# A low-rank side path on four column groups of the matmul array, contracted over 128 rows

## What was changed

The weight a is laid out in blocks of 32 columns (16 used, 16 zero). Each of the eight xa matmuls goes to one of four 32-column groups of the array by `tile_position`, two per group, so that four partial sums stand in PSUM at partitions 0, 32, 64 and 96. VectorE moves all 128 partitions to xaT and adds a column that is one in row 16 and zero elsewhere, which gives the row for the bias. b stands four times in B4, at rows 0, 32, 64 and 96, the bias in row 16, all else zero, and the closing matmuls contract over 128 rows. The staging tile of B4 is cleared by a VectorE memset in the first stage, and b is loaded four times.

```diff
+    one16_h = nc.inline_tensor((np.arange(128)[:, None] == 16).astype(np.float32), "one16_h").ap()
-        with nc.sbuf_tensor("fbst", [17, 1024], F32) as fbst:
+        with nc.sbuf_tensor("fbst", [128, 1024], F32) as fbst:
...
-        a_bf = sb("a_bf", 128, BF16)
-        B17 = sb("B17", 1024, BF16, 17)
-        xaT = sb("xaT", 256, BF16, 17)
+        a_bf = sb("a_bf", 256, BF16)
+        identf = over("identf", 128, F32)
+        B4 = sb("B4", 1024, BF16)
+        xaT = sb("xaT", 256, BF16)
+        one16 = sb("one16", 1, F32)
...
             for dc in range(8):
-                mm = t.matmul(out=X0[0:16, 0:128], lhsT=a_bf[:, dc * 16:(dc + 1) * 16],
-                              rhs=h2T[:, o + dc * 128:o + (dc + 1) * 128], start=(dc == 0), stop=(dc == 7))
+                q = 32 * (dc % 4)
+                mm = t.matmul(out=X0[q:q + 32, 0:128], lhsT=a_bf[:, dc * 32:(dc + 1) * 32],
+                              rhs=h2T[:, o + dc * 128:o + (dc + 1) * 128], start=(dc < 4), stop=(dc >= 4),
+                              tile_position=(0, q))
...
-                mm = t.matmul(out=F[:, hh * 512:(hh + 1) * 512], lhsT=xaT[0:17, (i % 2) * 128:(i % 2 + 1) * 128],
-                              rhs=B17[0:17, hh * 512:(hh + 1) * 512], start=False, stop=True)
+                mm = t.matmul(out=F[:, hh * 512:(hh + 1) * 512], lhsT=xaT[:, (i % 2) * 128:(i % 2 + 1) * 128],
+                              rhs=B4[:, hh * 512:(hh + 1) * 512], start=False, stop=True)
...
-            v.memset(xaT[:], 1.0).then_inc(bias_d, 1)
+            v.memset(a_bf[:], 0.0).then_inc(bias_d, 1)
...
-                    v.tensor_copy(out=a_bf[:], in_=a_f[:]).then_inc(bias_d, 1)
+                    v.tensor_copy(out=a_bf.ap().rearrange("p (dc r) -> p dc r", r=32)[:, :, 0:16],
+                                  in_=a_f.ap().rearrange("p (dc r) -> p dc r", r=16)).then_inc(bias_d, 1)
...
             v.tensor_scalar_mul(out=g0[:], in0=S0[:, 0:9], scalar1=1.0 / 32.0).then_inc(gc_ev, 1)
+            v.memset(fbst[:], 0.0).then_inc(fz_d, 1)
...
-            v.tensor_scalar_mul(out=B17[:], in0=fbst[:], scalar1=fq[0:17, 16:17]).then_inc(fw_d, 1)
+            v.tensor_scalar_mul(out=B4[:], in0=fbst[:], scalar1=fq[:, 16:17]).then_inc(fw_d, 1)
...
-            v.tensor_copy(out=xaT[0:16, (i % 2) * 128:(i % 2 + 1) * 128],
-                          in_=X0[0:16, 0:128]).then_inc(xa_ev, 1)
+            v.tensor_scalar_add(out=xaT[:, (i % 2) * 128:(i % 2 + 1) * 128], in0=X0[:, 0:128],
+                                scalar1=one16[:]).then_inc(xa_ev, 1)
...
-                sp.wait_ge(u_ev, 1)
-                sp.dma_start(out=fbst[0:16, :], in_=fb_h).then_inc(fb_ld, 16)
+                sp.wait_ge(fz_d, 1)
+                for q in range(4):
+                    sp.dma_start(out=fbst[32 * q:32 * q + 16, :], in_=fb_h).then_inc(fb_ld, 16)
```

More of the change, by code:

```diff
@@ L159, in build_nc @@
         xr = sb("xr", 4 * 1024, F32)
-        identf = sb("identf", 128, F32)
         mask = sb("mask", 128, F32)
-        a_bf = sb("a_bf", 128, BF16)
-        B17 = sb("B17", 1024, BF16, 17)
-        xaT = sb("xaT", 256, BF16, 17)
+        a_bf = sb("a_bf", 256, BF16)
[3 more added lines that the diff above has]
+        one16 = sb("one16", 1, F32)
         cq = sb("cq", 64, F32)
@@ L198, in build_nc @@
         vs_st = [sem(f"vs_st{i}") for i in range(8)]
-        fm_d, fq_d, fs_d, fw_d = (sem(n) for n in ("fm_d", "fq_d", "fs_d", "fw_d"))
+        fm_d, fq_d, fs_d, fw_d, fz_d = (sem(n) for n in ("fm_d", "fq_d", "fs_d", "fw_d", "fz_d"))
         gq_ld = [sem(f"gq_ld{i}") for i in range(3)]
@@ L432, in vector_prog @@
                 if k == 2:
-                    v.wait_ge(cst_ld, 16 * 6)
-                    v.tensor_copy(out=a_bf[:], in_=a_f[:]).then_inc(bias_d, 1)
+                    v.wait_ge(cst_ld, 16 * 7)
+                    v.wait_ge(bias_d, 1)
+                    v.tensor_copy(out=a_bf.ap().rearrange("p (dc r) -> p dc r", r=32)[:, :, 0:16],
+                                  in_=a_f.ap().rearrange("p (dc r) -> p dc r", r=16)).then_inc(bias_d, 1)
                     v.tensor_copy(out=bqb[:], in_=bcol[:, 0:8]).then_inc(bias_d, 1)
@@ L543, in quantize @@
                                 scalar1=MAGIC, scalar2=7.0, op0=ALU.subtract, op1=ALU.min).then_inc(fw_d, 1)
-            v.wait_ge(fb_ld, 32)
-            v.tensor_scalar_mul(out=B17[:], in0=fbst[:], scalar1=fq[0:17, 16:17]).then_inc(fw_d, 1)
+            v.wait_ge(fb_ld, 80)
+            v.tensor_scalar_mul(out=B4[:], in0=fbst[:], scalar1=fq[:, 16:17]).then_inc(fw_d, 1)
         def row_max(v, i):
@@ L717, in sync_prog @@
                 xa_load(sp, n)
-            for dst, src in ((identf, ident_f_h), (mask, mask_h), (a_f, fa_h)):
+            for dst, src in ((identf, ident_f_h), (mask, mask_h), (a_f, fa_h), (one16, one16_h)):
                 sp.dma_start(out=dst[:], in_=src).then_inc(cst_ld, 16)
```

## The computation

```python
def reference(x, Wq, bq, Wk, bk, Wv, bv, Wo, bo, kernel, bias, a, b):
    x = x + layernorm(attn(layernorm(x)))         # x: 16 sequences x 4096 x 1024
    x = x + layernorm(ffn(layernorm(x)))
def attn(x):                                      # causal, scores made positive
    q, k, v = x @ Wq.T + bq, x @ Wk.T + bk, x @ Wv.T + bv
    s = abs(q @ k.T / sqrt(1024))
    return softmax(where(causal, s, -inf)) @ v @ Wo.T + bo
def ffn(x):
    w = int4_round(kernel)                        # 1024 x 1024
    return x @ w + bias + (x @ a) @ b             # a: 1024 x 16, b: 16 x 1024
```

## Baseline

| what | before |
|---|---|
| median of three runs | 1865.41 us |
| profiled execution: its own time | 1865.12 us |
| profiled execution: span of the slowest core | 1863.6 us |
| spans of the eight cores | 1857.8 to 1863.6 us |
| mean granted TensorE clock of the cores | 0.979 to 0.982 |
| TensorE (PE) busy | 1749.6 us, 94% |
| VectorE (DVE) busy | 959.1 us, 51% |
| ScalarE (ACT) busy | 654.5 us, 35% |
| GpSimd (POOL) busy | 328.8 us, 18% |
| X matmuls, L407 | x512, median 219 ns |
| closing matmuls, L421 | x128, median 374 ns |

### Its profile

The page is one execution under the profiler, slowest core; times in us unless marked ns, Lnnn a source line. Parts: engine busy times, 40 slices in busy tenths (PEclk is TensorE's granted clock), DMA queues, the critical chain, the costliest instruction groups (busy, mean ns, idle before and its releaser), DMA issues.

```text
span 1863.6 us, 27209 instructions; the slowest of 8 cores (1857.8 to 1863.6 us)
## 1 busy us (share of the span) xinstructions
PE 1749.6 (94%) x8491; PEld 788.0 (42%) x8491; DVE 959.1 (51%) x1751; ACT 654.5 (35%) x841; POOL 328.8 (18%) x958
## 2 busy tenths in 40 slices
PE   3698889999999899999999999969999999999995
PEld 1243334444444344444444444434444444444442
DVE  2526665555532255555565655546566655444343
ACT  3232323333322234333433444324434334343321
POOL 1332111111100011221121112212222212111111
PEclk9899999999999999999999999989999999999998
DMA  9868879887631336555555554785544544533422
GB/s 301 237 179 220 184 199 221 199 172 156 136 102 40 62 91 148 121 115 140 129 123 120 148 126 106 169 259 140 111 134 114 128 116 126 116 79 83 95 63 62
DMA packets 355871, 259.49 MB, mean 139 GB/s; under 512 B 280449, under 2 KB 313601, under 8 KB 351634
## 3 DMA queue, kind: packets, MB, share of 16 engines
q1 hardware_dynamic: 316034, 215.29, 48.7%
q10 hardware_dynamic: 39696, 42.47, 7.6%
HBM read 122.44 MB, written 67.11 MB: 102 GB/s over the span
## 4 chain that ended last, share of the span: by engine, by line
PE 86%; DVE 4%; issue 3%; DMA 3%; POOL 2%; ACTq 1%; ACT 1%; SPq 0%; DVEq 0%; POOLq 0%
PE O L395 24%; PE S L376 23%; PE F L417 11%; PE S L310 10%; PE F L343 6%; PE O L343 5%; PE F L421 2%; PE X L407 2%; DMA h2T<-h 1%; DMA wst<-wq 1%; PE F L329 1%; PE O L329 1%; ACTq L787 1%; ACTq L607 1%; DVE fq L514 0%
## 5 line engine op out<-in xcount | busy, mean ns | idle before, releaser
L395 PE MATMUL O<-V,PT 128*128 128x512 bf16 x2112 | 468.6, 380 | 4.0 <-DVE xr L582 4.0
L376 PE MATMUL S<-hT,Gq 128*128 128x512 bf16 (+3 forms) x2304 | 466.9, 361 | 2.4 <-ACT SA L702 2.4
L702 ACT ACTIVATE SA<-S,cq 128x512 f32<-128x512 f32 (+3 forms) x288 | 185.1, 650 | 403.8 <-PE S L376 403.7
L376 PEld LDWEIGHTS S<-hT,Gq 128*128 128x128 bf16 x2304 | 221.2, 98 | 248.1 <-issue 3.3
L395 PEld LDWEIGHTS O<-V,PT 128*128 128x128 bf16 x2112 | 202.0, 98 | 265.9 <-issue 32.6
L310 PE MATMUL S<-hT,M 128*128 128x512 bf16 x1024 | 238.0, 387 | 22.9 <-ACT Gst L670 21.9
L417 PE MATMUL F<-W,h2T 128*128 128x512 bf16 x1024 | 238.8, 388 | 8.0 <-DVE xr L599 7.9
L556 DVE TENSOR_REDUCE st<-SA 128x1 f32<-128x512 f32 (+3 forms) x288 | 175.2, 634 | 72.0 <-ACT SA L702 64.7
L655 ACT ACTIVATE h<-xr,stA 128x1024 bf16<-128x1024 f32 x60 | 74.4, 1240 | 284.8 <-DVE junk L489 231.9
L310 PEld LDWEIGHTS S<-hT,M 128*128 128x128 bf16 x1024 | 101.2, 99 | 149.0 <-issue 33.7
L711 ACT ACTIVATE P<-SA,st 128x896 bf16<-128x896 f32 (+15 forms) x104 | 142.3, 1369 | 50.5 <-DVE st L565 50.4
(11 more groups left out here) (114 smaller groups left out, 1244.8 us busy)
## 6 DMA issues: line engine op xcount, KB each, us to landing
xr<-x SPq DMA_DIRECT2D x128, 512.0 KB, 5.4
y<-xr SPq DMA_DIRECT2D x64, 512.0 KB, 2.7
g_scr<-Gst ACTq DMA_DIRECT2D x64, 256.0 KB, 4.8
Gq<-g_scr SPq DMA_DIRECT2D x64, 256.0 KB, 3.6
h_scr<-hT SPq DMA_DIRECT2D x8, 1024.0 KB, 8.5
v_scr<-V ACTq DMA_DIRECT2D x8, 1024.0 KB, 9.1
hT<-h_scr SPq DMA_DIRECT2D x8, 1024.0 KB, 8.3
V<-v_scr SPq DMA_DIRECT2D x8, 1024.0 KB, 10.6
```

Of the source, the lines that this page charges most:

```text
L376: mm = t.matmul(out=SR[(j + 2) % 3][:, 0:wd], lhsT=Gq[:, (i % 3) * 1024 + dc * 128:(i % 3) * 1024 + (dc + 1) * 128], rhs=hT[:, sl * 4096 + ...
L395: mm = t.matmul(out=O[:, hh * 512:(hh + 1) * 512], lhsT=PT[:, (i % 2) * 4096 + blk * 128:(i % 2) * 4096 + (blk + 1) * 128], rhs=V[:, sl * ...
L702: s.activation(out=SA[:, c * 512:c * 512 + wd], in_=SR[(j + 2) % 3][:, 0:wd], func=AF.Abs, bias=cq[:, seq * 32 + tile:seq * 32 + tile + 1] ...
```

## On the chip

Run time went down by 1.4%.

The kernel got faster. Three of its four runs lie between 1837.33 and 1841.46 us, median 1840.00 us, beside a median of 1865.01 us for four runs of the kernel before on the same chip: 25 us less. The ratio is 0.9862, 95% interval 0.9843 to 0.9881. In the fourth run (1989.09 us) one die was granted a TensorE clock of about 0.89; it is left out of the ratio.

The account below looks back on a forecast made before the run. TensorE was taken to bound the kernel where the change acts. About 18.5 us from X plus 3 us from the closing matmuls, less 1.2 us for clearing, gave about 20 us saved: 1845 us, 8 times in 10 between 1836 and 1862.

Parts of the forecast that it names:

- X in four groups: Eight small matmuls of X (L407): four column groups stream together, 0.25 us instead of 0.54 per row tile, about 18.5 us saved.
- a floor of 27 ns: Issue of X's eight loads with eight matmuls: 27 ns a pair, as one-column matmuls show, 0.22 us per row tile.
- The closing pair: Closing matmuls (L421): extra 0.10 us, if from the 17-row shape, returns with 128 rows; 6 us in all, half counted, 3.
- Slower through changes of group: At X: groups do not overlap, each change costs about 0.05 us, X takes 0.94 us, kernel 1891 us; slower overall 0.12.
- The sum multiplied by 64: X and the closing matmuls come once per row tile; their savings were counted 64 times.
- 3.56 us of other matmuls: Between X's end and L421: these matmuls on TensorE cover VectorE's eviction of X, now 128 partitions instead of 16.
- The clearing pass: VectorE early on: clearing the 128x1024 staging tile, where a pass of that size took 1.23 us; 1.2 us counted lost.

## Looking back

### Why the prediction was right, and which terms were off

The forecast was 20 us saved, 1845 us; measured were 25 us, 1840.00 us, a ratio of 0.9862 (0.9843 to 0.9881). The main cause is that about 0.52 us per row tile left TensorE, the engine that sets the pace of the second stage, and that 52 of 63 steps passed it on: on one core 27.5 us there and minus 1.4 us in the rest, and as a mean of the cores 26.0 us in the stage. It has two parts that act separately. The column groups alone shortened X, the eight small matmuls that build xa, from 0.55 to 0.22 us per tile; with them alone a core's span was 14.9 us shorter as a mean. The contraction over 128 rows alone took 0.20 us per tile off the sixteen W matmuls and the closing pair behind them; with it alone a core's span was 11.3 us shorter as a mean, and the kernel took 1852.77 to 1854.78 us where the kernel before took 1863.95 to 1868.52.

**X in four groups: right in mechanism, near in size.** Forecast were 0.25 us left of 0.54; 0.23 were left. The number came out for another reason than the one given. That was a floor of 27 ns for issuing each load with its matmul, read from one-column matmuls; it does not hold here, since in the trace four matmuls in four groups start 3 ns apart. That the floor gave nearly the right sum was luck. Issuing the eight matmuls twice showed what the 0.23 us consist of: a second set costs 0.11 us, two rounds of about 55 ns, so the other 0.12 us are paid once per visit. With all eight in one group of the same 32-column form X took 0.55 us again, so it is the groups that run at once. The Trainium skill, TensorE: Matmul & The Clock Gate, Part 3, says that small matmuls placed in different tiles of the array run concurrently; this case's starts, 3 ns apart in four column groups, agree.

**The closing pair: counted at half of half.** The prediction saw the closing pair's extra 0.10 us, thought it might come from the 17 rows, and booked 3 of 6 us. The whole 0.10 us came back, and as much again at the end of the W matmuls, which the prediction took as untouched. This is the mis-sized term: 3 us forecast, 0.20 us in each step that is not waiting, some 10 us over the 52. What lies behind it shows in the weight loads: with 17 rows the closing load began together with its own matmul, with 128 rows 0.21 us ahead of it, under the last W matmuls. In the starts of the kernel before (medians over the 64 tiles), the step from the last W matmul to the closing pair is 0.312 us and the step out of it 0.307 us, where neighbours of one form lie 0.216 us apart: about 0.095 us at each change of form. With 128 rows all of these steps are 0.216 us. Only 17 and 128 rows were run, so what a count between them costs is not shown. The Trainium skill, TensorEngine Tiling (Array Packing), Key Properties, says that changing the tiling mode, not just the tile, drains TensorE. It does not say whether a matmul over 17 rows is such a change; if it is, the two steps of 0.31 us agree.

**Slower through changes of group: no.** The forecast named as the way to slower that the groups do not overlap and that each change of group costs 0.05 us. Between groups the trace shows 3 ns; a cost sits at the change between the full array and the small form, and it was there before the change too.

**What was not forecast: the steps that give nothing back.** The sum multiplied by 64. In eleven steps, most of them big tiles that follow a small one, TensorE waits for VectorE's pass over F or for the copy of xa, or for a transfer at the seam of the two sequences and at the end. There a saving only lengthens the wait: its total for VectorE's pass over F went from 8.0 to 10.2 us. Issuing X twice in six such tiles left five of the six steps unchanged within 0.01 us, and in six tiles where TensorE waited for nothing it lengthened each step by 0.11 us. At 0.52 us a step the eleven left out about 6 us of a full gain of some 33, and they lost another 1.4 us: 0.08 us in each of five and 1.02 us in one. The 0.08 us come from VectorE's pass from X to xaT, which takes 0.35 us instead of 0.28; the forecast counted on 3.56 us of other matmuls to cover it, and in these steps they do not. In the one step TensorE's granted clock fell to 0.50 behind a wait of 1.89 us.

**The clearing pass: too small to see.** 1.2 us were booked as lost; the pass took 0.91 us, and the second stage starts within the same spread of cores as before.

**The sum.** Taken over all 64 tiles, the closing pair's gain was booked about 10 us too low (3 instead of 13), X's 2 us too low, and the clearing as a loss of 1.2 us that cannot be seen; the steps that wait took back about 7 us that the forecast did not subtract. These errors partly cancelled, which is luck, and leave the 6 us by which the second stage gained more than the 20 forecast.

### What to carry to other kernels

When a small matmul of another shape sits between full-array ones, price it by start-to-start distances of itself and of both neighbours: here 0.20 of the 0.52 us gained per tile stood at its edges, some 0.095 us each, and padding 17 rows with zeros to 128 removed two such edges at no cost seen in the traces. Splitting an accumulation over four column groups and summing the parts in a contraction that runs anyway needs no extra pass (the one that moves the parts grew from 0.28 to 0.35 us), and is worth it where TensorE sets the pace. Count a saving per step only in the steps that do not wait for another engine, and look at the granted clock behind the waits that it lengthens.

### What the runs showed of the hardware

- Eight 128-column matmuls in four column groups run as two rounds of four: starts 3 ns apart within a round, rounds 55 to 66 ns apart; a second set of eight adds 0.11 us.
- The order in the program did not matter (0.24 us for 0,0,1,1,2,2,3,3 beside 0.23): a matmul whose group is busy lets those of other groups go ahead. The Trainium skill, TensorE: Matmul & The Clock Gate, Part 3, calls matmuls strictly first in, first out; the four starts within 20 ns in this order, where two matmuls of one group lie 55 ns or more apart, speak against that, as far as starts without names can show it.
- A change of form between neighbours (128 to 17 rows and back) costs about 0.095 us each way, and the next weight load is not hidden across it: it starts with its own matmul, where between neighbours of one form it starts 0.21 us ahead. X seems still to pay as much twice per tile, though no run takes it away: it starts 0.256 us after the last score matmul of 384 columns, where such matmuls follow each other at 0.162 us, and W starts 0.152 us after X's last matmul, where one round takes 0.055.
- TensorE's granted clock fell to 0.50, the lower of its two levels, behind a wait of 1.89 us in six of eight cores, and stayed at 1.00 in the other two behind the same wait; at 0.50 the 512-column matmuls started 0.427 us apart instead of 0.216.
